# Own logits from pre-added column pairs, a new order of the tile loops, and the last adjacency tile in two transfers

## What was changed

The own logits of the lower and upper member of a pair of columns are added before the product: ScalarE scales the odd columns of x, VectorE scales the even ones and adds, and TensorE then needs 4 products with a column of ones in place of 8 pairs. GpSimd, ScalarE, VectorE and TensorE get new orders of their calls. The last adjacency tile is loaded in two transfers, its upper half first; GpSimd marks a quarter of its columns and VectorE the next. The totals' extras are formed for two tiles at a time. New names of buffers and semaphores (pair_x, pair_ready, last_upper_loaded, last_absent_ready) are left out.

```diff
...
 rh_hi = [sb(f"rh_hi_{u}", [P, H], F32R) for u in range(2)]
 rh_lo = [sb(f"rh_lo_{u}", [P, H], F32R) for u in range(2)]
-bH, bV, bTiny = bank[0:2], bank[2:4], bank[4:6]
+bH, bV = bank[0:2], bank[2:4]
 bM, bG, bC = bank[0:2], bank[2:4], bank[4:6]
...
 yT_psum = bank[4]
 nwa_psum = bank[6][:, 0:2 + P]
+own_psum = bank[5][:, 0:HT]
 all_empty_psum = bank[5][:, HT:HT + 1]
 HU = H // 2
...
         sp.dma_start(head_in[:, 0:FIRST], head[:, 0:FIRST]).then_inc(first_loaded, 16)
         sp.dma_start(xT[:], x_turned).then_inc(x_loaded, 16)
         sp.dma_start(head_in[:, FIRST:HEAD], head[:, FIRST:HEAD]).then_inc(head_loaded, 16)
-        for t in range(NT):
+        for t in range(NT - 1):
             sp.dma_start(adj_in[:, t, 0:N], adj_turned[t * P:(t + 1) * P, :]).then_inc(adj_loaded[t], 16)
+        sp.dma_start(adj_in[:, NT - 1, H:N], adj_turned[(NT - 1) * P:N, H:N]).then_inc(last_upper_loaded, 16)
+        sp.dma_start(adj_in[:, NT - 1, 0:H], adj_turned[(NT - 1) * P:N, 0:H]).then_inc(adj_loaded[NT - 1], 16)
         def turn_low(t):
             sp.wait_ge(adj_loaded[t], 16)
             sp.dma_start(adjT[:, t, 0:H].bitcast(F32), adj_in[:, t, 0:H]).then_inc(low_copied[t // HT], 16)
...
         def mark_absent(t):
             pool.wait_ge(adj_loaded[t], 16)
-            pool.tensor_scalar(absent[:, t, :], adj_in[:, t, 0:H], -ABSENT, ABSENT, ALU.mult, ALU.add)\
+            c = slice(0, H if t < NT - 1 else HU)
+            pool.tensor_scalar(absent[:, t, c], adj_in[:, t, c], -ABSENT, ABSENT, ALU.mult, ALU.add)\
                 .then_inc(absent_ready, 1)
         def add_gates():
...
             pool.tensor_scalar(g_hi[:, t, :], hs[:, t, :], prob[:, t, H:H + 1], 1.0, ALU.mult, ALU.mult)\
                 .then_inc(g_hi_ready, 1)
-        for t in range(AHEAD):
-            mark_absent(t)
-        for t in range(NT):
-            if t < NT - 1:
-                scale_h(t)
-            if t + AHEAD < NT:
-                mark_absent(t + AHEAD)
-            weigh_high(t)
+        mark_absent(0)
+        mark_absent(1)
+        scale_h(0)
+        mark_absent(2)
+        weigh_high(0)
+        mark_absent(3)
+        scale_h(1)
+        weigh_high(1)
+        mark_absent(4)
+        scale_h(2)
+        mark_absent(5)
+        weigh_high(2)
+        scale_h(3)
+        weigh_high(3)
+        mark_absent(6)
+        scale_h(4)
+        weigh_high(4)
+        mark_absent(7)
+        scale_h(5)
+        weigh_high(5)
+        scale_h(6)
+        weigh_high(6)
+        weigh_high(7)
         add_gates()
         subtract_gates()
         round_gates()
...
             act.activation(bV[t][:], bV[t][:], ACT.Prelu, scale=ALPHA, alpha=1.0 / ALPHA)\
                .then_inc(row_logit_ready, 1)
-        def own_logits(k):
-            c = slice(2 * k, 2 * k + 2)
-            act.wait_ge(c_in_psum, k + 1)
-            act.activation(own_logit[:, c], bTiny[k][:, 0:2], ACT.Prelu, scale=ALPHA, alpha=1.0 / ALPHA)\
+        def own_logits():
+            act.wait_ge(c_in_psum, 1)
+            act.activation(own_logit[:], own_psum, ACT.Prelu, scale=ALPHA, alpha=1.0 / ALPHA)\
                .then_inc(own_logit_ready, 1)
         def round_high(t):
-            act.wait_ge(adj_loaded[t], 16)
+            act.wait_ge(adj_loaded[t] if t < NT - 1 else last_upper_loaded, 16)
             act.activation(adjT[:, t, H:N + 1], adj_in[:, t, H:N + 1], ACT.Identity, accum_out=deg[:, t:t + 1])\
                .then_inc(deg_ready, 1)
...
             act.activation(prob[:, t, :], nlogit[:, t, :], ACT.Exp, bias=nmax[:, t:t + 1], scale=-1.0,
                            accum_out=psum_[:, t:t + 1]).then_inc(prob_ready, 1)
+        act.wait_ge(x_loaded, 16)
+        act.wait_ge(nwa_ready, 1)
+        act.activation(pair_x[:], xT[:, 1:N:2], ACT.Identity, scale=nwa[:, 1:2]).then_inc(pair_ready, 1)
         row_logits(0)
-        own_logits(0)
         act.wait_ge(const_ready, 6)
         round_high(0)
-        copy_h(0)
+        own_logits()
+        row_logits(1)
         round_high(1)
         exponentials(0)
-        own_logits(1)
-        row_logits(1)
+        copy_h(0)
+        exponentials(1)
         round_high(2)
-        exponentials(1)
         round_high(3)
+        exponentials(2)
+        round_high(4)
+        exponentials(3)
+        round_high(5)
         copy_h(1)
-        exponentials(2)
-        for t in range(HT - 1, NT):
-            if t + 1 < NT:
-                round_high(t + 1)
-            exponentials(t)
+        exponentials(4)
+        round_high(6)
+        exponentials(5)
+        round_high(7)
+        exponentials(6)
+        exponentials(7)
         act.activation(table_in[:, 0:1], eps[:], ACT.Sqrt)
...
                           ALU.mult, ALU.subtract).then_inc(natt_ready, 1)
         dve.wait_ge(nwa_in_psum, 1)
         dve.tensor_copy(nwa[:], nwa_psum).then_inc(nwa_ready, 1)
+        dve.wait_ge(x_loaded, 16)
+        dve.wait_ge(nwa_ready, 1)
+        dve.wait_ge(pair_ready, 1)
+        dve.scalar_tensor_tensor(out=pair_x[:], in0=xT[:, 0:N:2], scalar=nwa[:, 0:1], in1=pair_x[:],
+                                 op0=ALU.mult, op1=ALU.add).then_inc(pair_ready, 1)
         def own_column(t):
             dve.wait_ge(deg_ready, t + 1)
-            dve.wait_ge(own_logit_ready, t % HT // 2 + 1)
+            dve.wait_ge(own_logit_ready, 1)
             dve.tensor_scalar(nlogit[:, t, H:H + 1], deg[:, t:t + 1], -LIFT,
                               own_logit[:, t % HT:t % HT + 1], ALU.mult, ALU.max).then_inc(c_col_ready, 1)
+        def mark_last_absent():
+            dve.wait_ge(adj_loaded[NT - 1], 16)
+            dve.tensor_scalar(absent[:, NT - 1, HU:H], adj_in[:, NT - 1, HU:H], -ABSENT, ABSENT,
+                              ALU.mult, ALU.add).then_inc(last_absent_ready, 1)
+
         def logits(t):
+            if t == NT - 1:
+                dve.wait_ge(last_absent_ready, 1)
             dve.wait_ge(absent_ready, t + 1)
             dve.wait_ge(c_col_ready, t + 1)
             dve.wait_ge(row_logit_ready, t // HT + 1)
...
             dve.wait_ge(logit_ready, 2 * k + 2)
             dve.tensor_scalar(empty[:, c], nmax[:, c], ABSENT / 2, None, ALU.is_ge).then_inc(empty_ready, 1)
-        def extras(t):
-            c = slice(t, t + 1)
-            dve.wait_ge(deg_ready, t + 1)
-            dve.tensor_scalar(extra[:, c], deg[:, c], 1.0 - H, deg[:, c], ALU.mult, ALU.max)\
-               .then_inc(extra_ready, 1)
+        def extras(k):
+            c = slice(2 * k, 2 * k + 2)
+            dve.wait_ge(deg_ready, 2 * k + 2)
+            dve.scalar_tensor_tensor(out=extra[:, c], in0=deg[:, c], scalar=1.0 - H, in1=deg[:, c],
+                                     op0=ALU.mult, op1=ALU.max).then_inc(extra_ready, 2)
         def totals(t):
             c = slice(t, t + 1)
...
         own_column(0)
         logits(0)
+        own_column(1)
         extras(0)
-        own_column(1)
         logits(1)
         totals(0)
-        extras(1)
         invert(0)
-        mark_empty(0)
-        own_column(2)
-        extras(2)
-        logits(2)
         totals(1)
         invert(1)
+        shared_weights(0, 2)
+        own_column(2)
+        logits(2)
+        weigh_low(0)
+        mark_empty(0)
         own_column(3)
-        shared_weights(0, 2)
+        extras(1)
         logits(3)
-        extras(3)
         totals(2)
-        mark_empty(1)
-        weigh_low(0)
+        weigh_low(1)
+        own_column(4)
         invert(2)
-        own_column(4)
-        extras(4)
         logits(4)
         totals(3)
-        weigh_low(1)
+        mark_empty(1)
+        invert(3)
         own_column(5)
-        invert(3)
-        extras(5)
+        shared_weights(2, 2)
+        extras(2)
         logits(5)
+        weigh_low(2)
         totals(4)
-        shared_weights(2, 2)
+        weigh_low(3)
+        invert(4)
         own_column(6)
-        invert(4)
-        weigh_low(2)
+        mark_empty(2)
         logits(6)
         totals(5)
         own_column(7)
         invert(5)
-        extras(6)
+        extras(3)
+        mark_last_absent()
         logits(7)
         totals(6)
-        mark_empty(2)
         invert(6)
-        extras(7)
-        weigh_low(3)
         shared_weights(4, 3)
         totals(7)
         mark_empty(3)
         invert(7)
+        scale_last_h()
         weigh_low(4)
-        scale_last_h()
         weigh_low(5)
         weigh_low(6)
-        shared_weights(7, 1)
         def first_statistics(u, p):
             dve.wait_ge(y_in_psum[u], p + 1)
...
             if u == 0:
                 first_statistics(0, 0)
                 first_aggregate(0, 0)
+                shared_weights(7, 1)
                 first_statistics(0, 1)
-                weigh_low(7)
                 copy_all_empty()
             invert_deviation(u, 0)
             if u == 0:
                 first_aggregate(0, 1)
+                weigh_low(7)
             dve.wait_ge(yrs_ready[u], 1)
```

(67 more changed lines are left out.)

## What the kernel has to compute

```python
h = x @ others_weight
u1, u2 = h @ a1, h @ a2
e = u1[:, idx1] + u2[:, idx2]            # idx from pairs of positions
e = where(e >= 0, e, 0.1 * e)
att = softmax(where(adj > 0, e, -9e15), axis=1)
x = layernorm(x + att @ h + x @ self_weight)
h = x
for _ in range(5):
    m = adj @ h                          # in_matrix = out_matrix = adj
    av = concat([m, m])
    z = sigmoid(av @ w3.T + b3 + h @ u3.T + c3)
    r = sigmoid(av @ w4.T + b4 + h @ u3.T + c3)
    h = (1 - z) * h + z * tanh(av @ w5.T + b5 + (r * h) @ u5.T + c5)
return layernorm(x + h)
```

## The kernel as it stood

| what | value |
|---|---|
| time, median of 3 runs | 117.29 us (116.72 to 117.74) |
| the profiled execution: its own time | 117.17 us |
| its span on the slowest core | 115.4 us (the cores: 114.7 to 115.4) |
| TensorE matmul busy | 107.9 us, 93% of the span |
| VectorE busy | 69.5 us, 60% |
| ScalarE busy | 65.4 us, 57% |
| GpSimd busy | 52.5 us, 45% |
| granted TensorE clock of the cores | 0.982 to 0.995 of full speed |
| share of TensorE in the chain that ended last | 85% |

### Its profile

One profiled execution on the slowest core, in us unless ns is written; L12 is line 12 of the kernel. 1 busy time (PEld: TensorE's weight loads), 2 busy tenths in 40 slices (PEclk: granted clock), 3 DMA queues, 4 the chain that ended last, 5 costly groups with the idle time before them and its releaser, 6 DMA issues.

```text
span 115.4 us, 1689 instructions; the slowest of 8 cores (114.7 to 115.4 us)
## 1 busy us (share of the span) xinstructions
PE 107.9 (93%) x526; PEld 84.9 (74%) x526; DVE 69.5 (60%) x219; ACT 65.4 (57%) x143; POOL 52.5 (45%) x79
## 2 busy tenths in 40 slices
PE   5999998999999999999999999999999999999900
PEld 3559786998788877887777877778877788775800
DVE  0202798999872578524797328776158962347980
ACT  4007979872876877313865228682257832464980
POOL 4013549969646442950408801259304199536000
PEclk9999999999999999999999999999999999999996
DMA  2999999970000000000000000000000000000013
GB/s 60 202 306 298 342 304 386 407 282 38 0 3 0 6 0 0 0 0 0 0 0 3 6 0 0 0 0 0 0 0 0 0 0 6 0 0 0 0 45 137
DMA packets 3464, 8.16 MB, mean 71 GB/s; under 512 B 512, under 2 KB 1024, under 8 KB 3456
## 3 DMA queue, kind: packets, MB, share of 16 engines
q1 hardware_dynamic: 3312, 7.93, 21.4%
q10 hardware_dynamic: 144, 0.13, 0.3%
HBM read 5.44 MB, written 0.52 MB: 52 GB/s over the span
## 4 chain that ended last, share of the span: by engine, by line
PE 85%; ACT 5%; DVE 3%; issue 3%; POOL 1%; DVEq 0%; POOLq 0%
PE bank L1051 32%; PE bank L1064 6%; PE bank L1060 6%; PE bank L1061 6%; PE bank L933 5%; PE bank L984 5%; PE bank L1121 4%; PE bank L1070 2%; PE bank L1072 2%; PE bank L1079 2%; PE bank L1000 2%; PE bank L1109 2%; PE bank L1105 2%; PE bank L1104 2%; PE bank L1004 2%
## 5 line engine op out<-in xcount | busy, mean ns | idle before, releaser
L1051 PE MATMUL bank<-adjT,hN_hi 128*128 128x512 f32 x80 | 23.7, 396 | 0.0
L1051 PE MATMUL bank<-adjT,hN_lo 128*128 128x512 f32 x80 | 22.8, 399 | 0.0
L394 POOL TENSOR_TENSOR adj_in<-adj_in,hT 128x512 f32<-128x512 f32 x6 | 7.8, 1292 | 27.0 <-ACT adj_in L524 27.0
L1051 PEld LDWEIGHTS bank<-adjT,hN_hi 128*128 128x128 f32 x80 | 14.9, 188 | 3.3
L1051 PEld LDWEIGHTS bank<-adjT,hN_lo 128*128 128x128 f32 x80 | 14.7, 188 | 3.0
L793 DVE TENSOR_TENSOR m_lo<-bank,m_hi 128x512 fp32r<-128x512 f32 x10 | 6.9, 689 | 12.0 <-ACT m_hi L510 12.0
L510 ACT ACTIVATE m_hi<-bank 128x512 fp32r<-128x512 f32 x10 | 6.0, 598 | 13.3 <-PE bank L1051 13.3
L1060 PE MATMUL bank<-m_hi,gate_hi 128*128 128x512 f32 x29 | 12.6, 433 | 0.0
L1064 PE MATMUL bank<-m_lo,gate_hi 128*128 128x512 f32 x29 | 11.6, 401 | 0.0
L1061 PE MATMUL bank<-m_hi,gate_lo 128*128 128x512 f32 x29 | 11.4, 394 | 0.0
L389 POOL TENSOR_TENSOR hT_lo<-hT,hT_hi 128x512 fp32r<-128x512 f32 x8 | 10.3, 1292 | 0.7
(11 more groups left out here) (142 smaller groups left out, 224.0 us busy)
## 6 DMA issues: line engine op xcount, KB each, us to landing
adj_in<-adj_turned SPq DMA_DIRECT2D x8, 512.0 KB, 11.6
adjT<-adj_in SPq DMA_DIRECT2D x8, 256.0 KB, 7.9
xT<-x_turned SPq DMA_DIRECT2D x1, 512.0 KB, 5.2
gate_in<-gate_w SPq DMA_DIRECT2D x1, 512.0 KB, 8.5
out<-adj_in SPq DMA_DIRECT2D x1, 256.0 KB, 2.3
head_in<-head SPq DMA_DIRECT2D x1, 128.0 KB, 5.1
out<-adj_in SPq DMA_DIRECT2D x1, 128.0 KB, 1.8
out<-adj_in ACTq DMA_DIRECT2D x1, 128.0 KB, 2.6
```

Of the source, the lines that this page charges most:

```text
L394: pool.tensor_tensor(rest[u], rest[u], before(n)[u][:], ALU.mult).then_inc(rest_ready[u], 1)
L1051: i = pe.matmul(bM[o][:], part[k][:, q, :], adjT[:, k * HT + q, cols(o)], start=(first and part is parts[0] and q == 0), stop=(last and pa ...
```

## Measured

New time over old: 1.0071, so slower.

The changed kernel takes 117.92 us in the median (117.67 to 120.27, 10 runs), the kernel before 117.06 us (10 runs); the ratio is 1.0071, with a 95% interval of 1.0045 to 1.0098. It is slower by 0.7%, and the forecast of 116.6 us lies on the other side.

What follows compares the result with a forecast made beforehand. The prediction took TensorE's thin backlog up to the first adjacency product as the bound: of up to 1.7 us freed only 0.6 us reaches the end, the last tile's chain changes cancelling, giving 116.6 us, range 115.5 to 117.6.

Steps and rivals of the forecast that it cites:

- TensorE's work bounds the stage, and everything behind it shifts with it: TensorE has a backlog from 18.18 us to the first adjacency product at 28.64 us; the end moves as much as that product.
- the 1.2 us of small products taken out: Own logits on TensorE: sixteen small products become four, so about 1.2 us of its work goes.
- GpSimd's new order lets TensorE fill its idle time before 18.18 us: GpSimd no longer holds g_hi of tile 1 behind tile 4's mark; with the removed products, together up to 1.7 us.
- Only 0.6 us can be gained before the last scaled h is waited for: Last tile's scaled h is ready at 24.84 us, TensorE takes it up at 25.43 us; beyond that gain it waits for VectorE.
- The changes in the last tile's chain cancel: Last tile, landing to total: 0.3 us saved by the halved mark offsets extra VectorE work and ScalarE's later 0.58 us copy.
- the halved mark of absent edges: Last tile's mark, half of it taken on by VectorE: makes that tile's chain about 0.3 us shorter.
- ScalarE's later copy of h: ScalarE's copy of the second half of h, 0.58 us, moves from before its wait for tile 4 to behind it.
- The strongest way to a slower kernel: Copy of h or extra VectorE work delays the last scaled h over 0.6 us, then late weigh_low holds upper rows: 117.9 us.
- the late product of tile 7: The later weigh_low of tile 7 on VectorE then holds the upper rows; part of the 117.9 us case.

## Afterwards

### Why the prediction was wrong

The main cause of the measured 0.86 us: VectorE's new list takes longer from the logits of tile 4 to those of the last tile, tile 7, 5.11 us in place of 4.24 (means of the eight cores), and TensorE's shorter backlog behind them gives back only 0.55 us (5.67 in place of 6.22, up to the first adjacency product of the gated steps). With 0.29 us lost up to the logits of tile 4, that product comes 0.61 us later in the mean, at 28.89 us. Everything behind it takes the same time as before, 86.7 against 86.8 us.

That it is the orders was shown by putting them back: with all four engines' orders as before, and the own logits from added pairs and the last tile's mark shared by GpSimd and VectorE kept, the stretch took 4.41 us and the kernel 1.0031 times the time of before (0.9984 to 1.0078). This interval overlaps that of the changed kernel (1.0045 to 1.0098), so the time alone does not show it; the stretch does, and so does the span. The mean span of the eight cores varies less than that of the slowest one; over all executions behind the ratios it is 114.7 to 115.0 us in the series of the kernel before, 115.7 us changed, 115.05 us with the orders put back, against 115.00 us of the kernel before on the same chip.

Point by point:

- **TensorE's work bounds the stage, and everything behind it shifts with it.** The second half held: in the kernel before and the eight others with a ratio the rest of the span was 86.6 to 87.0 us in the mean. The first half failed for the 1.2 us of small products taken out. With the cheaper own logits alone in the kernel before, the stretch behind the logits of tile 7 stayed at 6.22 us, and TensorE's idle time between 12 us and the first adjacency product, nearly all of it waits for other engines, grew from 0.43 to 1.51 us in the mean of the cores: the work had been taken out ahead of waits. That kernel was slower by 0.3% (ratio 1.0029, 1.0002 to 1.0057); in the mean of the cores its span was 115.09 us against 115.00, so most of the 0.3% is that the slowest core lay further from the others. Its first logits came 1.36 us behind the first mark of absent edges, with 1.14 us before.
- **GpSimd's new order lets TensorE fill its idle time before 18.18 us.** It did not come about either. The wait for GpSimd's product g_hi of tile 1 (0.52 us on the core that was read) is gone, but TensorE waits 1.50 us or more on every core for the scaled h of tile 0, where before it waited 0.30 to 0.37 us for it, on three cores.
- **Only 0.6 us can be gained before the last scaled h is waited for.** The size was about right, 0.55 us, but the wait that ends the gain is another. TensorE came to wait for GpSimd's scaled h of tile 6, on all eight cores, and not for VectorE's of tile 7. At tile 6 its backlog, the time between the scaled h and the products that take it up, had been 0.52 us and was 0.05 us, and from there to the adjacency product its work took 4.00 us in place of 4.09. The new orders gave 0.41 us of the 0.55, the rest was there with all orders put back.
- **The changes in the last tile's chain cancel.** This is the step that failed. The prediction took it that the halved mark of absent edges, worth 0.3 us, would pay for VectorE's additional work and for ScalarE's later copy of h, and so put the sum of the three at nothing. The last scaled h came 1.02 us later (25.41 against 24.39 us), and that of tile 6 with it. The halved mark paid nothing, because the logits of tile 7 did not wait for GpSimd but for VectorE's own list, which had no wait for another engine left. Between the logits of tiles 4 and 7 it had as many products g_lo as before (two), but also a mark of its own (0.29 us), two short marks of empty rows (0.16 us each, overlapping their neighbours in part), and a pause of 0.30 us without a cause in the profile. These come to about 0.9 us, which accounts for most of what the list got longer: 0.87 us in the mean, 1.04 us on the five cores where the old list took 4.06 to 4.07 us. With one g_lo moved behind and the mark back on GpSimd the stretch fell from 5.11 to 4.78 us, of which 0.22 us came back behind it, as TensorE has the product with this g_lo there; the remaining gain was too small to be seen in the time (ratio 1.0066, 1.0046 to 1.0085). The marks of empty rows and the pause were not taken out by themselves, so their shares are read from the trace and not shown by a run.
- **The strongest way to a slower kernel** named 117.9 us, by the copy of h behind tile 4, VectorE's extra work, and the late product of tile 7. VectorE's part came about; that the time fits to 0.02 us is chance, as the two others did not. The copy did not matter: with ScalarE's old order the stretch stayed at 5.13 us. The late product did not either: the last stretch got shorter, not longer.
- **What the prediction did not look at** is how the four lists fit together. VectorE's new list forms the logits of tile 2 behind the total of tile 1, and so behind ScalarE's exponentials of tile 1. With ScalarE's order alone put back the kernel was slower than the changed one (ratio 1.0112), with VectorE's and TensorE's alone slower still (1.0143), in both cases by 0.6 us or more up to the logits of tile 4. Putting just the logits of tile 2 back, in VectorE's and ScalarE's list, gave 1.0153: they then waited 0.45 us for a mark that GpSimd's list holds behind the scaling of tile 0. With GpSimd's marks of tiles 2 and 3 earlier too, about half of this loss came back (1.0084). From the logits of tile 1 to those of tile 4 the changed lists as a set are about as good as the old ones (5.63 against 5.53 us); it is behind them that they are worse.

Left open: the price of the mark shared by GpSimd and VectorE by itself was not timed; from the logits of tile 6 to those of tile 7 it took 1.46 us with it and 1.22 us without, under the orders of before. Why the own logits alone slow the kernel is shown only in part: the trace has 0.22 us at the first logits, and 0.17 us of the later product (28.67 against 28.28 us) lie in stretches that also vary with the landing of the tiles. A ratio for the changed kernel with the own logits of before is missing; its stretches up to the logits of tile 7 (5.49 us from tile 1 to 4, 5.21 us from tile 4 to 7) are those of the changed kernel to within 0.14 us, so the own logits are not what made them long.

### What to carry to other kernels

Busy TensorE ahead of a wait is no stock to take from: look where the next wait for another engine stands, and count only the work behind it. Where four engines go through fixed lists, price a new order by writing down, for each engine, what stands between two successive calls that matter (here the logits of one tile and of the next); once that engine has no wait left, a call put in there is paid for good, nearly whole where it stands between calls that do not need each other (0.24 us for a mark of 0.29 us), and less where it fills the gap between a call and the next that needs its result (0.10 us for a product of 0.34 us). Change such lists as a set, and judge them as a set: with one or two of the four engines' lists put back the kernel was slower than with all or none.

### What the runs showed of the hardware

A tiny operation of VectorE can be held by GpSimd. The extras of two tiles, 128x2 with both inputs in SBUF, take 0.15 us as a rule. Where GpSimd's mark of absent edges (128x512, 0.62 us) had begun 0.08 us earlier, they took 0.54 us and ended with it; this was so on all eight cores of the kernel with the logits of tile 2 put early, and on one of eight of the changed kernel. The kernel with early logits of tile 2, core 3, GpSimd and VectorE:

```profile
16.94 0.62 POOL L319 TENSOR_SCALAR absent<-adj_in 128x512 f32<-128x512 f32 x1
```

```profile
17.02 0.54 DVE L669 SCALAR_TENSOR_TENSOR extra<-deg 128x2 f32<-128x2 f32 x1
17.49 0.74 DVE L655 CUSTOM_DVE_ANT_0 nlogit<-bank,absent,nlogit 128x512 f32<-128x512 f32 x1
```

The logits behind them start 0.47 us after them, where it is 0.21 us without the overlap. The Trainium skill (SBUF — State Buffer, section on the two separate sides) states that a VectorE operation with two SBUF inputs and a GpSimd operation that reads SBUF lock each other out for a whole instruction; the trace agrees, with 0.54 against 0.15 us. The single extras of before had the form with one tensor and a scalar, and took 0.19 to 0.21 us beside the same marks. So two of them in one were cheaper only where GpSimd was quiet. The kernel before had it too, at the weights, which also read two inputs in SBUF: those of tiles 2 and 3 (128x2) took 0.53 and 0.55 us on cores 2 and 5, which is most of why the old list was at 4.71 and 4.62 us there and not at 4.07, and those of the last tile (128x1) took 1.00 us on six cores beside a GpSimd sum of 1.00 us (core 3):

```profile
24.81 1.00 POOL L318 TENSOR_TENSOR gate_sum<-gate_in 128x384 f32<-128x384 f32 x1
```

```profile
24.82 1.01 DVE L646 TENSOR_TENSOR weight<-prob,rtotal 128x1 f32<-128x1 f32 x1
```

In the changed kernel the weights of the last tile stand later in the list and took 0.12 to 0.13 us.

VectorE also made one pause of 0.30 to 0.32 us with no cause in the profile. It stands ahead of the weights of tiles 2 and 3, on all eight cores, in every kernel with VectorE's new list, and on none with the list of before. In the kernel with the new orders and the own logits of before, where VectorE has one operation less ahead of it, the pause stands one call later (0.38 us, core 3, VectorE):

```profile
19.53 0.16 DVE L678 TENSOR_TENSOR weight<-prob,rtotal 128x2 f32<-128x2 f32 x1
20.08 0.17 DVE L661 SCALAR_TENSOR_TENSOR extra<-deg 128x2 f32<-128x2 f32 x1 [0.38 <-issue]
```

So it goes with a place in VectorE's list, not with an operation: in all these kernels it stands ahead of VectorE's 36th instruction. Why, and why the old list shows none, was not tested. It is about a third of the 0.87 us by which VectorE's stretch from the logits of tile 4 to those of tile 7 grew.
